# Two grouped attentions a block deeper in their pipeline, heads of 96 packed into three chunks of 128, and the values' product as three single passes

**Profiler page.** One profiled execution on the slowest core, in us unless ns is written; L12 is line 12 of the kernel. 1 busy time (PEld: TensorE's weight loads), 2 busy tenths in 40 slices (PEclk: granted clock), 3 DMA queues, 4 the chain that ended last, 5 costly groups with the idle time before them and its releaser, 6 DMA issues.

```text
span 2041.7 us, 23433 instructions
## 1 busy us (share of the span) xinstructions
PE 1753.7 (86%) x7960; PEld 1225.8 (60%) x7960; DVE 1168.3 (57%) x2003; ACT 609.9 (30%) x1840; POOL 367.3 (18%) x336
## 2 busy tenths in 40 slices
PE   3998569999999998996999989899998965799788
PEld 2766347676667673553767767676776744455344
DVE  6886662726354565747456373654637375465594
ACT  2776441313131231522223141322313123111121
POOL 3351322100202001004130321313022025000000
PEclk7999679999999999997999999999999997799989
DMA  5110200000000121000111111101111014000000
GB/s 189 34 37 11 80 1 4 21 15 23 15 23 16 62 82 57 0 1 0 51 43 41 38 50 60 48 36 43 43 36 58 21 44 136 0 0 0 1 12 30
DMA packets 26820, 74.73 MB, mean 37 GB/s; under 512 B 6456, under 2 KB 7800, under 8 KB 23560
## 3 DMA queue, kind: packets, MB, share of 16 engines
q1 hardware_dynamic: 19304, 58.59, 8.4%
q0 software_dynamic: 7456, 15.42, 2.9%
HBM read 62.84 MB, written 7.73 MB: 35 GB/s over the span
## 4 chain that ended last, share of the span: by engine, by line
PE 68%; DVE 14%; issue 6%; ACTq 3%; ACT 3%; DVEq 2%; POOL 2%; POOLq 1%; SPq 0%; DMA 0%
PE bank L71 31%; PE bank L2122 7%; PE bank L1098 4%; PE bank L2159 4%; PE bank L1041 4%; PE bank L1396 3%; PE bank L365 2%; DVE slab L1289 2%; PE bank L1076 2%; ACTq L1161 2%; DVE small L1281 2%; PE bank L1598 1%; DVE slab L1312 1%; PE bank L352 1%; DVEq L890 1%
## 5 line engine op out<-in xcount | busy, mean ns | idle before, releaser
L71 PE MATMUL bank<-x_part,x_part 128*128 128x512 f32 (+2 forms) x2176 | 619.6, 406 | 10.1 <-DVE X L1330 10.1
L71 PEld LDWEIGHTS bank<-x_part,x_part 128*128 128x128 f32 (+2 forms) x2176 | 401.8, 188 | 121.3 <-DVE X L1330 22.9
L1191 POOL TENSOR_TENSOR x_part<-slab,x_part 128x2048 fp32r<-128x2048 f32 (+5 forms) x50 | 157.9, 3178 | 405.8 <-ACTq L1128 405.0
L1158 ACT ACTIVATE slab<-bank,small 128x128 f32<-128x128 f32 (+1 forms) x384 | 149.3, 401 | 187.8 <-DVE small L1281 186.6
L71 PE MATMUL bank<-x_part_-4096_87,x_part 128*128 128x512 f32 x512 | 165.4, 401 | 8.5 <-DVE slab L1260 6.8
L1098 PE MATMUL bank<-slab 128*96 128x512 f32 (+1 forms) x256 | 129.5, 608 | 47.8 <-DVE slab L1312 47.8
L2122 PE MATMUL bank<-slab 128*128 128x512 f32 (+1 forms) x384 | 150.1, 548 | 0.7 <-ACT slab L2039 0.7
L1041 PEld LDWEIGHTS bank<-slab 96*128 96x128 f32 (+1 forms) x1024 | 127.8, 194 | 25.2 <-issue 24.1
L1281 DVE TENSOR_REDUCE small<-bank 128x4 f32<-128x512 f32 (+1 forms) x96 | 83.1, 866 | 96.5 <-PE bank L1041 96.5
L1041 PE MATMUL bank<-slab 96*128 96x128 f32 (+1 forms) x1024 | 131.1, 277 | 0.0
L71 PE MATMUL bank<-x_part_-4096_71,x_part 128*96 128x512 f32 x384 | 125.0, 401 | 1.7 <-DVE x_part L1235 1.7
(11 more groups left out here) (271 smaller groups left out, 2664.6 us busy)
## 6 DMA issues: line engine op xcount, KB each, us to landing
slab<-in_wq SPq DMA_DIRECT2D x8, 1024.0 KB, 4.7
slab<-in_wo SPq DMA_DIRECT2D x8, 1024.0 KB, 4.8
slab<-in_ctxT SPq DMA_DIRECT2D x2, 2048.0 KB, 7.9
quantised_gate_up<-slab SPq DMA_DIRECT2D x16, 256.0 KB
slab<-in_wq SPq DMA_DIRECT2D x4, 768.0 KB, 4.3
slab<-in_wo SPq DMA_DIRECT2D x4, 768.0 KB, 5.5
slab<-in_ctx SPq DMA_DIRECT2D x8, 256.0 KB, 2.8
x_kbd_part<-x_k_part SPq DMA_DIRECT2D x128, 16.0 KB
```

The lines of the kernel that those rows point to most:

```text
L71: mm = pe.matmul(to, l, r, start=first and i == 0, stop=last and i == 2)
L1158: act.activation(Eb[b % 2][:, at:at + nk], bank[:, 2 * (b % 2) + at // 512, at % 512:at % 512 + nk], ACT.Exp, bias=nm[b % 2][:, h:h + 1], ...
L1191: pool.tensor_tensor(low_[0:n], w[0:n], high[0:n].bitcast(F32), ALU.subtract)
```

**Old kernel.**

| what | before |
|---|---|
| median of 3 runs | 2042.17 us (2041.33 to 2044.64) |
| the profiled execution, and its span | 2043.47 us, 2041.7 us |
| TensorE matmuls busy | 1753.7 us (86%) |
| VectorE busy | 1168.3 us (57%) |
| ScalarE busy | 609.9 us (30%) |
| GpSimd busy | 367.3 us (18%) |
| ScalarE, one 96x512 tile out of a bank (L1148) | 595 ns mean |
| VectorE, copy of the turned tile (L1312), 128x1024 / 128x512 | 1212 / 681 ns mean |
| mean granted TensorE clock | 0.937 |

**Computes.**

```python
# layer 1: 16 query heads, 4 key/value heads of 96, keys of context and tokens (256 a batch)
# layer 3: 32 query heads, 8 key/value heads of 128, keys of the context (128 a batch), biases
q = query @ Wq                  # G = 4 query heads for each key/value head
k, v = kv @ Wk, kv @ Wv
scores = einsum('bkgqd,bksd->bkgqs', q, k) * HD ** -0.5
attn = softmax(scores, axis=-1)
out = einsum('bkgqs,bksd->bkgqd', attn, v)
return out.reshape(...) @ Wo
```

**Change tried.** Queries and output weights of layer 1 are packed: four heads of 96 become three chunks of 128, each the first 96 rows of one of the heads 0 to 2 and, below them, 32 rows of head 3 (the weights are reordered on the host). So the query projection of a half has three chains of twelve passes, not four, and the output product three `product3`, not four. VectorE's eviction of a chunk and both evictions of `O_` are split so that the tails find their place. In both attentions the copy of the turned tile becomes a high part (ScalarE) and a low part (VectorE, after it), the values are kept in two parts in the same way, and the values' product is a `product3`. The loop is a block deeper: scores of b+2 follow the turning of b, and the values' product of b-1 follows them. Layer 1's buffers lie elsewhere in the arena, and the low part of the values and some scratch in `rows`, which are free by then. Loads of x and the mask share a semaphore.

```diff
+            packed = HD < P
+            NQ, QW, TAIL = (3, P, P - HD) if packed else (G, HD, 0)
...
 def pe_f(pe):
-                        for h in range(G):
+                        for c in range(NQ):
                             to = next_bank()
                             for k in range(KC):
-                                mm = product3(pe, to[0:HD, :], [w[:, k, h * HD:(h + 1) * HD] for w in wq],
+                                mm = product3(pe, to[0:QW, :], [w[:, k, c * QW:(c + 1) * QW] for w in wq],
                                               [x[:, k, half * 512:(half + 1) * 512] for x in xp], k == 0, k == KC - 1)
...
                     turn_v(NV - 1)
+                    scores(1)
 
                     def turn_E(b):
                         pe.wait_ge(s_EN, g * B + (b + 1 + n0))
+                        if b:
+                            pe.wait_ge(s_ET, g * B + (b + n0))
+                        elif not prep:
+                            pe.wait_ge(s_v, g * NV + (NV + v0))
...
-                        for h in range(G):
-                            mm = product3(pe, Y_, [x[0:HD, h * P:(h + 1) * P] for x in oT[b % 2]],
-                                          [w[0:HD, h, :] for w in wo], h == 0, h == G - 1)
+                        for c in range(NQ):
+                            mm = product3(pe, Y_, [x[0:QW, c * P:(c + 1) * P] for x in oT[b % 2]],
+                                          [w[0:QW, c, :] for w in wo], c == 0, c == NQ - 1)
...
                         for s in range(nsrc):
-                            mm = pe.matmul(O_[0:HD, :], v[:, s, b, :], ET[b % 2][:, s * 512:(s + 1) * 512],
-                                           start=(s == 0), stop=(s == nsrc - 1))
+                            mm = product3(pe, O_[0:HD, :], [w[:, s, b, :] for w in v],
+                                          [w[:, s * 512:(s + 1) * 512] for w in ET[b % 2]], s == 0, s == nsrc - 1)
...
                     for b in range(B):
-                        if b + 1 < B:
-                            scores(b + 1)
                         turn_E(b)
+                        if b + 2 < B:
+                            scores(b + 2)
+                        if b:
+                            values(b - 1)
                         if b >= 2:
                             out_product(b - 2)
-                        values(b)
                         if prep and b in (0, 2, 4):
                             turn_w(b // 2)
+                    values(B - 1)
                     out_product(B - 2)
                     out_product(B - 1)
 def act_f(act):
+                    def v_high(c, s, half):
+                        act.wait_ge(s_tv, g * NV + (c + 1 + v0))
+                        act.activation(v[0][:, s, half * 4:(half + 1) * 4, :],
+                                       bank[:, v_bank[c % 2], 0:4 * HD].rearrange("p (b n) -> p b n", b=4),
+                                       ACT.Copy).then_inc(s_vh, 1)
+
+                    def ET_high(b):
+                        act.wait_ge(s_T, g * B + (b + 1 + n0))
+                        act.activation(ET[b % 2][0], flat(T), ACT.Copy).then_inc(s_ETh, 1)
...
-                            act.activation(oT[b % 2][0][0:HD, :], O_[0:HD, :], ACT.Copy).then_inc(s_oT, 1)
+                            high_ = oT[b % 2][0]
+                            for c in range(NQ):
+                                act.activation(high_[HD:P, c * P:(c + 1) * P], O_[c * TAIL:(c + 1) * TAIL, NQ * P:G * P],
+                                               ACT.Copy)
+                            act.activation(high_[0:HD, 0:NQ * P], O_[0:HD, 0:NQ * P], ACT.Copy)
+                            act.drain().then_inc(s_oT, 1)
                     exps(0)
...
+                    exps(1)
                     for b in range(B):
-                        if b + 1 < B:
-                            exps(b + 1)
-                        o_out(b)
-                        if b == 5 and not last:
+                        ET_high(b)
+                        if b + 2 < B:
+                            exps(b + 2)
+                        if b:
+                            o_out(b - 1)
+                        if b == 6 and not last:
                             act.wait_ge(s_wqkv, g * 48 + 96)
                             high(qkv)
+                    o_out(B - 1)
 def dve_f(dve):
...
                     mx(0)
                     for c, (s, half) in enumerate([(s, half) for s in range(nsrc) for half in range(2)]):
+                        if c == NV - 1:
+                            en(0)
                         v_out(c, s, half)
-                    en(0)
+                    mx(1)
                     for b in range(B):
+                        dve.wait_ge(s_ETh, g * B + (b + 1 + n0))
+                        dve.tensor_tensor(ET[b % 2][1], flat(T), ET[b % 2][0].bitcast(F32), ALU.subtract).then_inc(s_ET, 1)
+                        if b + 2 < B:
+                            mx(b + 2)
                         if b + 1 < B:
-                            mx(b + 1)
+                            en(b + 1)
                         if b:
                             o_low(b - 1)
-                        dve.wait_ge(s_T, g * B + (b + 1 + n0))
-                        dve.tensor_copy(ET[b % 2], flat(T)).then_inc(s_ET, 1)
-                        if b + 1 < B:
-                            en(b + 1)
                         if b >= 2:
                             add_out(dve, g, b - 2, last)
```

More of the change, by code:

```diff
@@ L95, in build @@
         X = sb("X", [P, B * D])
+        at_rows = nc.sbuf_base
         rows = sb("rows", [P, NROW])
@@ L155, in build @@
         f0_wd = [w[:, 2 * KC * I0:NW0].rearrange("p (k n) -> p k n", k=2) for w in f0_split]
-        s_x, s_rows = [sem(f"x_loaded_{i}") for i in range(2)], sem("rows_loaded")
-        s_cst, s_w0x, s_mask = sem("constants_loaded"), sem("w0x_loaded"), [sem(f"mask_loaded_{i}") for i in range(2)]
+        s_x, s_rows = sem("x_loaded"), sem("rows_loaded")
+        s_cst, s_w0x, s_mask = sem("constants_loaded"), sem("w0x_loaded"), [sem("mask_loaded"), sem("x_and_mask_rest_loaded")]
         s0_set = sem("x0_zeros_set")
@@ L252, in build @@
         s0_xn, s0_K, s0_Q, s0_V = sem("x0_xn"), sem("x0_k"), sem("x0_q"), sem("x0_v")
-        s0_kf, s0_kh, s0_kl = sem("x0_k_out"), sem("x0_k_high"), sem("x0_k_low")
+        s0_kf, s0_kh, s0_kl = sem("x0_k_out"), sem("x0_k_high_then_gqa_values_high"), sem("x0_k_low")
         s0_qh, s0_ql, s0_vs = sem("x0_q_high"), sem("x0_q_low"), sem("x0_values")
@@ L531, in dve_x0 @@
             dve.drain().then_inc(s0_set, 1)
-            dve.wait_ge(s_x[0], 16)
+            dve.wait_ge(s_x, 16)
             for b in range(2):
@@ L606, in dve_x0 @@
             mx(0, 1)
-            dve.wait_ge(s_x[1], 16)
+            dve.wait_ge(s_mask[1], 32)
             for b in range(2, B):
@@ L610, in dve_x0 @@
             dve_variances(dve, 2, B)
-            dve.wait_ge(s_mask[1], 16)
             masks(2)
@@ L903, in build @@
         s_vo, s_tv, s_v = sem("gqa_vT_out"), sem("gqa_vT_turned"), sem("gqa_v")
+        s_ETh, s_vh, n_vh = sem("gqa_ET_high"), s0_kh, B
         s_xl, s_cs, s_hi = sem("gqa_xT_low"), sem("gqa_context_split"), sem("gqa_high_parts")
@@ L916, in gqa @@
             scale = float(HD) ** -0.5
-            NCH = 2 * G + 4 * nsrc
-            o = SCR
+            packed = HD < P
+            NQ, QW, TAIL = (3, P, P - HD) if packed else (G, HD, 0)
+            NCH = 2 * NQ + 4 * nsrc
+            o = SCR if L == 3 else WG + KC * (G + 2) * HD + (G * HD // P) * D
             part = lambda at, a, n: parts12(f"x{L}", at, a, n)
@@ L928, in gqa @@
             wq = (part(take(KC * G * HD), KC, G * HD), part(WG, KC, G * HD))
[L929 to L933, removed]
+            W_K = WG + KC * G * HD
+            W_V, W_O = W_K + KC * HD, W_K + 2 * KC * HD
+            wk = (part(W0F + 8192, KC, HD), part(W_K, KC, HD))
+            wv = (part(W0F + 8192 + KC * HD, KC, HD), part(W_V, KC, HD))
+            wo = (part(take(NQ * D), NQ, D), part(W_O, NQ, D))
+            wq_raw, wk_raw, wv_raw = raw(WG, KC, G * HD), raw(W_K, KC, HD), raw(W_V, KC, HD)
+            wo_raw = raw(W_O, NQ, D)
             qT = view(take(G * TOK), G * TOK).rearrange("p (h n) -> p h n", h=G)
             kT = view(take(nsrc * TOK), nsrc * TOK).rearrange("p (s n) -> p s n", s=nsrc)
-            v = view(take(nsrc * B * HD), nsrc * B * HD).rearrange("p (s b n) -> p s b n", s=nsrc, b=B)
+            NVW = nsrc * B * HD
+            row0 = ROWS["invg"][0]
+            v_low = nc.alloc_sbuf_tensor_at(f"x{L}_v_low", [P, NVW], F32R, offset=at_rows + 4 * row0)
+            v = [w.rearrange("p (s b n) -> p s b n", s=nsrc, b=B)
+                 for w in (part(take(NVW), 1, NVW)[:, 0, :], v_low[:, :])]
             Eb = [view(take(G * nk), G * nk) for _ in range(2)]
-            ET = [view(take(G * nk), G * nk) for _ in range(2)]
```

(82 more changed lines are left out.)

**Effect.** Run time went up by 2.0%.

The changed kernel took 2085.19 us (2083.43 to 2086.77, four runs) beside 2043.41 us for the one before in the same sessions: a ratio of 1.0204, 95% interval 1.0192 to 1.0216. It is 2% slower, where 3.5% faster was forecast.

What follows compares the result with a forecast made beforehand. The prediction took TensorE to bound the grouped attentions. It summed 37 us from the first (22.6 projection, 15 blocks) and 34 from the second to 71 us saved, giving 1971 us, 1945 to 1996 in 8 of 10 cases.

Steps and rivals of the forecast that it cites:

- TensorE bounds layer 1: First grouped attention: TensorE's work fills each 7.12 us block without a gap and falls to about 6.1 us.
- the ring over ScalarE and VectorE: First attention's block: turned tile's high and low parts, maxima, exponentials, output's high part, 6.7 to 6.9 us in sum.
- the last two blocks of a group: First attention: no exponentials stand ahead of these, so they should run at TensorE's pace; 3.7 us saved a group, 15 in all.
- Packing: First attention: removes 96 query projection passes in four groups, 22.6 us, and three output product passes a block, 0.7 us.
- Layer 3, forecast at 34 us faster: Second grouped attention, not packed: 4.3 us saved a group, 34 in eight.
- half of a group's 9 us of waiting: Second attention: later values' product covers the wait for VectorE's copy; quantisation and group boundary stay, so half is given back.
- The stretch of 85 us: Second attention: time taken for one group, with TensorE busy for 76 us of it.
- 1.3 us from the three passes: Second attention: values' product as three passes (0.7 us) instead of 0.85 us saves about 1.3 us a group.
- 37 were forecast: First attention's whole gain in us: 15 in the blocks of its groups, together with the shorter query projection.
- The outcome on the slow side: Serial high and low parts stretch first attention's blocks to 8.3 us, second's by 0.4: about 2055 us; chance of slower 0.04.

Runs made afterwards that it cites:

- the slowest kernel: Changed kernel with the loop not deeper and, on ScalarE, exponentials of b+1 before the turned tile's high part of b: 2241.86 us, ratio 1.0971 to the kernel before.

**Why the prediction was wrong.**

**The main cause.** The exponentials of block b+2 stand ahead of the output's high part of block b-1 in ScalarE's queue, and the low parts, the addition and the next maxima stand behind one another in VectorE's. That closes a ring of 8.02 us a layer 1 block, where a block took 7.12 before. Moving that high part ahead of the exponentials, and nothing else, cuts the ring; it took the kernel from 2085.19 to 2003.95 us, against 2043.41 for the kernel before; 37 of these 81 us lie in layer 1 and 43 in layer 3. A second cost of nearly the size of the slowdown lies in the first blocks of each group: with the split of the turned tile undone alone, the ring still in place, the kernel took 2045.35 us.

**The forecast said that TensorE bounds layer 1 and that its work falls from 7.12 to about 6.1 us a block. The second half was right and didn't decide.** A layer 1 group lost 9 us of TensorE's busy time and still grew from 111.3 to 114.2 us. With the ring cut the blocks in the middle of a group ran at 6.15 to 6.52 us.

**The step that failed: the ring over ScalarE and VectorE was drawn through the wrong items.** The prediction had high part of the turned tile 1.0, its low part 1.2, maxima 1.2, exponentials 2.0, output's high part 1.3: 6.7 to 6.9 us, less than a block took. Its sizes were right, the items weren't. The trace shows exponentials to output's high part in 2.03 us, that part 1.37, the output's low part and drain 1.57, addition 0.67, the turned tile's low part 1.13, maxima 1.25: 8.02 us. VectorE's 2.2 us of output's low part and addition were taken to run beside the ring. But VectorE can't take the next turned tile's low part, which has long been possible, ahead of an output's low part for which it still waits. The order of its queue makes the latter a part of the ring, and the turned tile's high part, which was counted, finishes under it. The timeline of the changed kernel (start us, length, engine, line, operation, idle before and releaser):

```profile
614.27 0.82 ACT L1200 ACTIVATE x_part<-bank 32x128 fp32r<-32x128 f32 x3
...
615.10 0.49 ACT L1202 ACTIVATE x_part<-bank 96x384 fp32r<-96x384 f32 x1
615.64 0.89 DVE L1348 TENSOR_TENSOR x_part<-bank,x_part 32x128 fp32r<-32x128 f32 x3 [2.06 <-ACTq L1203]
615.68 1.02 ACT L1181 ACTIVATE x_part<-bank 128x1024 fp32r<-128x1024 f32 x1
...
617.88 1.21 DVE L1361 TENSOR_TENSOR x_part<-bank,x_part 128x1024 fp32r<-128x1024 f32 x1
```

VectorE stood idle for 2.06 us until ScalarE had drained the output's high part; the turned tile's high part (L1181) ended at 616.70, and its low part (L1361) began only at 617.88. With the turned tile's split taken out altogether the blocks were still 8.03 us apart.

The prediction also let the last two blocks of a group run at TensorE's pace, since no exponentials stand ahead of them. They didn't: behind the turning at 629.69 the values' product waited 2.44 us for the output's low part, and the next turning came 8.46 us later, at 638.15. Such a distance was 5.9 us before (620.70 to 626.63).

**Packing, forecast at 22.6 us for the projection and more in the loop, was a loss here.** The projection did get shorter: its long stretch at the start of a group takes 32.9 us, and 39.1 with packing undone. But the eviction of the output in four pieces on each engine makes the ring longer: with packing undone the block fell from 8.02 to 6.80 us, TensorE's own pace, and the kernel from 2085.19 to 2071.21 us. The 48 passes a group that packing saves (24 in the projection and 24 in the output products, 45 us in all at 0.235 us each) were worth less than the pieces. With the ring cut packing may well pay, since TensorE's work decides there; that pair wasn't run.

**Layer 3, forecast at 34 us faster, was 20 us slower, because no ring was worked out for it.** It is the same ring with 5 us (maxima at 1130.94 and 1135.91), by itself less than the 5.5 us that a block took before. But in three of eight blocks VectorE's quantisation of the next layer's weights (L889 and the lines behind it) stands in it, between the output's low part and the next turned tile:

```profile
1138.95 0.75 DVE L1344 SCALAR_TENSOR_TENSOR x_part<-bank,small,x_part 128x512 fp32r<-128x512 f32 x1 [1.51 <-ACT x_part L1195]
...
1139.62 0.74 DVE L1383 SCALAR_TENSOR_TENSOR X<-bank,tcol,X 128x512 f32<-128x512 f32 x1
...
1140.28 0.68 DVE L889 TENSOR_REDUCE small<-bank 128x32 f32<-128x512 f32 x1
...
1142.83 0.68 DVE L1361 TENSOR_TENSOR x_part<-bank,x_part 128x512 fp32r<-128x512 f32 x1
1143.43 0.68 DVE L1328 TENSOR_REDUCE small<-bank 128x4 f32<-128x512 f32 x1
```

These are lines of the changed kernel's timeline. From 1135.91 to 1143.43 it is 7.52 us, and such a pair of blocks takes 12.49 us, where a pair took 10.97 before. The prediction let half of a group's 9 us of waiting go; the changed kernel waits 10.5 to 12.0 us. With the ring cut, layer 3's stage fell from 826.6 to 783.3 us (806.2 before). That the quantisation itself is to blame for a share of this is read from the trace; a kernel without it wasn't run.

Two steps of the forecast for layer 3 don't hold as written. The stretch of 85 us that it took for a group isn't one; a group is 88.4 us, with TensorE busy for 79.4, so the 9 us of waiting stand. And its terms, 1.3 us from the three passes and half of 9 us, would add up to 5.8 us a group, 46 in eight; 4.3 and 34 were put down.

**The forecast size was too large even with the ring cut.** The kernel with the high part moved saved 39 us, not 71: 17 in layer 1, where 37 were forecast, and 23 in layer 3, where it was 34. The prediction had no term for the first blocks of a group. Before the second turning TensorE waits 5.05 us in layer 1 and 3.62 in layer 3, where the kernel before didn't wait; that kernel waited instead for the copy of the turned tile, 3.7 us a group in layer 1 and 3.9 in layer 3. In balance TensorE's idle time in a layer 1 group rose from 5.6 to 11.9 us, 25 us in four groups, and in a layer 3 group it went from 9.0 to between 7.2 and 8.1 us. The split of the turned tile is a part of the fill: without it the two waits were 2.71 and 1.76 us. How much a quicker start would give back wasn't tried.

Part of layer 3's gain has a source that the prediction didn't name. In seven groups of the kernel before one normalisation took 3.17 us while GpSimd was busy with the next group's weights, and TensorE waited 3.22 us for it; in the changed kernel, and with the ring cut, the mean is 0.72 us. That wait comes to 7 x 3.2 = 22 us (an estimate), nearly as much as layer 3's whole gain with the ring cut.

**The outcome on the slow side was named with the wrong reason.** It put 2055 us on serial high and low parts of the turned tile, which would stretch each layer 1 block to 8.3 us. The blocks did stretch, to 8.02 us, but undoing the split left them at 8.03; the 40 us that it gave back (2045.35 us) lie in the first blocks of each group. So the split made the fill longer and the steady blocks no slower. In a loop that isn't deeper, in the one order tried on VectorE, the split does hurt in every block (7.61 us a block, 2076.38 us). What stretched the steady blocks of the deeper loop was the order in its queues.

**What to carry to other kernels.**

When a loop is made deeper, draw the ring through each in-order queue, not through the data alone: for every item write what stands ahead of it on its engine and what that item waits for, once around until a block comes back to itself. An engine that is busy for 34% or 57% can set the pace; put an eviction that others wait for ahead of long work for a later block. Count the fill of the deeper loop once for each group, less the waits that it replaces, and count the pieces of an eviction that packing splits before the passes that it saves.

**What the runs showed of the hardware.**

After its longest waits here TensorE ran at the lower of its two clock levels. Windows of the changed kernel around the start of a layer 1 group (columns as above):

```profile
585.00:590.00 5.00, 0.22 (x2) 0.02 (x1) 3.45 (x4) 2.48 (x8) 0.00 (x0) 0.85 0.00 0
590.00:592.00 2.00, 1.73 (x8) 1.73 (x9) 0.21 (x1) 0.79 (x4) 0.00 (x0) 0.50 0.00 0
592.00:594.00 2.00, 2.00 (x12) 2.00 (x11) 0.67 (x1) 1.02 (x1) 0.00 (x0) 0.50 0.00 0
```

After 5.05 us without work the granted clock is 0.50 (1.2 GHz) for the turning and most of the scores behind it: eight turnings took from 590.27 to 592.03, 1.76 us, and 0.93 in the next block (598.25 to 599.18). So the wait costs more than its length. It isn't so after every wait: the 3.62 us before the second turning of a layer 3 group were followed by the lower level in one group (four turnings in 1.12 us from 1121.19) and not in the next (0.66 us from 1211.89). The Trainium skill, page "TensorE: Matmul & The Clock Gate", section "What's actually happening", says that the throttled clock is the default and that activity releases it; the trace agrees. In the slowest kernel, where the values' product waited up to 4.9 us in layer 1's blocks (72.1 us in 23 waits between 300 and 720 us), the mean granted clock was 0.89 over 120 us of layer 1, against 0.96 in a group of the changed kernel. How much of its 2241.86 us is clock wasn't separated.

An eviction in pieces isn't priced by its columns. On ScalarE the output's 512 columns took 0.59 us in one piece of 96x512; three pieces of 32x128, one of 96x384 and the drain took 1.37 (614.27 to 615.64).

The same VectorE operation can take several times as long while GpSimd works. The normalisation of a 128x512 tile takes 0.69 us as a rule; in the kernel before this one took 3.17:

```profile
1126.40 3.17 DVE L1289 TENSOR_TENSOR slab<-slab,small 128x512 f32<-128x512 f32 x1
```

GpSimd's three operations on the next group's weights (L1191) ran from 1124.52 to 1131.95, around it. In the kernel whose loop isn't deeper it was 5.41 us from 1140.77, with GpSimd at work from 1138.68 to 1145.63. A VectorE operation that reads a bank kept its time beside GpSimd (0.69 us at 1139.10). That the one causes the other is read from these times together and wasn't tested.
